# LightGCN scores: R^T over 125 partitions in natural stripes, one copy of X, later Q held back

## The edit

The stripes now begin every 32 items, the last being 29 wide, so that 125 rows hold a chunk in natural order. R^T is a host array of 125 rows per pair instead of 128, and its transfers, Z, di and PE's products over them use rows 0 to 124. The identity takes the place of the one-hot matrix, whose load goes. ScalarE no longer makes a second copy XN of the item features, since X is in natural order and serves both uses. POOL waits for Vs before it makes the bias and Q of tiles 4 to 15. The warm-up products write the column sums' bank in place of the transposes' bank.

```diff
-            sp.dma_start(spread[:, :], item_places).then_inc(s_spread, 16)
             for j in range(PAIRS):
-                sp.dma_start(RT[:, j, :, :, :], ratings_T[j]).then_inc(s_RT[j], 16)
+                sp.dma_start(RT[0:IC, j, :, :, :], ratings_T[j]).then_inc(s_RT[j], 16)
 
             for j in range(PAIRS - 2):
                 for s in range(2):
...
-            act.wait_ge(s_X, 1)
-            act.wait_ge(s_fw, 1)
-            nc.scalar.activation(XN[:, :], PB[B_X][:, 0:HALF], ACT.Identity, bias=FW[:, H:H + 1]).then_inc(s_XN, 1)
...
             biased(0, 0, 4)
+            pool.wait_ge(s_Vs, 2)
             biased(1, 4, 4)
             degrees_scaled(1)
             pool.wait_ge(s_sdeg, 2)
...
-            items = PB[B_X][:, 0:HALF]
-            nc.vector.tensor_scalar(XT[:, :].rearrange("p (c a r) -> p c a r", a=STRIPES, r=ONE),
-                                    bass.AP(items.tensor, items.offset,
-                                            [list(items.ap[0]), [IC, CH // 2], [STEP, STRIPES], [1, ONE]]),
-                                    FW[:, H:H + 1], None, ALU.add).then_inc(s_X, 1)
+            nc.vector.tensor_scalar(X[:, :], PB[B_X][:, 0:HALF], FW[:, H:H + 1], None, ALU.add).then_inc(s_X, 1)
...
-            nc.vector.tensor_tensor(Z[:, :, :].rearrange("p (b c) h -> p c b h", b=2),
-                                    PB[B_XT][:, 0:CH * H].rearrange("p (c b h) -> p c b h", b=2, h=H),
-                                    di[:, :].rearrange("p (b c) -> p c b", b=2).unsqueeze(3)
-                                    .to_broadcast([P, CH // 2, 2, H]), ALU.mult).then_inc(s_Z, 1)
+            nc.vector.tensor_tensor(Z[0:IC, :, :].rearrange("p (b c) h -> p c b h", b=2),
+                                    PB[B_XT][0:IC, 0:CH * H].rearrange("p (c b h) -> p c b h", b=2, h=H),
+                                    di[0:IC, :].rearrange("p (b c) -> p c b", b=2).unsqueeze(3)
+                                    .to_broadcast([IC, CH // 2, 2, H]), ALU.mult).then_inc(s_Z, 1)
             dve.wait_ge(s_DI, 1)
-            dve.wait_ge(s_XN, 1)
-            nc.vector.tensor_tensor(V1[:, :], PB[B_DI][:, 0:HALF], XN[:, :], ALU.mult).then_inc(s_V1, 1)
+            nc.vector.tensor_tensor(V1[:, :], PB[B_DI][:, 0:HALF], X[:, :], ALU.mult).then_inc(s_V1, 1)
...
             def warm(columns):
-                nc.tensor.matmul(PB[B_XT][:, 0:columns], zeros[:, :].to_broadcast([P, P]),
+
+                nc.tensor.matmul(PB[B_CS][:, 0:columns], zeros[:, :].to_broadcast([P, P]),
                                  zeros[:, :].to_broadcast([P, columns]), start=True, stop=True)
 
             def embed(k):
...
                 chunks = source.rearrange("p (k i) -> p k i", k=CH)
+                sums = PB[B_CS][:, 0:CH * ONE].rearrange("p (k r) -> p k r", k=CH)
                 for a in range(STRIPES):
-                    last = nc.tensor.matmul(PB[B_CS][ONE * a:ONE * a + ONE, 0:CH * ONE], ones[:, :],
-                                            chunks[:, :, STEP * a:STEP * a + ONE], start=first, stop=final)
+                    width = min(ONE, IC - ONE * a)
+                    last = nc.tensor.matmul(sums[ONE * a:ONE * a + ONE, :, 0:width], ones[:, :],
+                                            chunks[:, :, ONE * a:ONE * a + width], start=first, stop=final)
...
-                    last = nc.tensor.transpose(PB[B_XT][:, c * P:(c + 1) * P], XT[:, c * P:(c + 1) * P], ident)
+                    last = nc.tensor.transpose(PB[B_XT][0:IC, c * P:(c + 1) * P], X[:, c * IC:(c + 1) * IC], ident)
                 last.then_inc(s_XT, 1)
 
             def item_scales():
                 pe.wait_ge(s_di, 1)
-                pe.wait_ge(s_spread, 16)
                 for c in range(CH // 2):
                     for b in range(2):
                         k = CH // 2 * b + c
                         last = nc.tensor.matmul(PB[B_DI][H * b:H * b + H, c * IC:(c + 1) * IC],
-                                                di[:, k:k + 1].to_broadcast([P, H]), spread[:, :],
+                                                di[0:IC, k:k + 1].to_broadcast([IC, H]), ident[0:IC, 0:IC],
                                                 start=True, stop=True, skip_group_check=True)
                 last.then_inc(s_DI, 1)
 
...
-                        nc.tensor.matmul(bank[H * s:H * s + H, at:at + k * P], Z[:, c, :],
-                                         RT[:, first:first + k, c, s, :],
+                        nc.tensor.matmul(bank[H * s:H * s + H, at:at + k * P], Z[0:IC, c, :],
+                                         RT[0:IC, first:first + k, c, s, :],
                                          start=(g < 2 and c == 0), stop=False, skip_group_check=True)
...
-    ratings_T = np.zeros((8, 128, 6, 2, 128), dtype=ratings.dtype)
-    item_places = np.zeros((128, items // 6), dtype=ratings.dtype)
-    item_of = np.arange(items // 6)
-    stripe = np.minimum(item_of // 31, 3)
-    place = 32 * stripe + item_of - 31 * stripe
-    ratings_T[:, place] = by_tile.transpose(1, 4, 3, 2, 0)
-    item_places[place, item_of] = 1
+    ratings_T = by_tile.transpose(1, 4, 3, 2, 0)
```

More of the change, by code:

```diff
@@ L13, in lightgcn_scores @@
     small: bass.AP,
-    item_places: bass.AP,
     scores: bass.AP,
@@ L36, in lightgcn_scores @@
     ONE = 32
-    STRIPES, STEP = P // ONE, IC // 4
+    STRIPES = P // ONE
     FIRST, LATE = 2, TILES - 3
@@ L73, in lightgcn_scores @@
         EW = sb("EW", [P, PAIRS, 2, H])
-        XT = sb("XT", [P, CH // 2 * P])
-        XN = sb("XN", [P, HALF])
+        X = sb("X", [P, HALF])
         half_neg = sb("half_neg", [P, TILES])
@@ L83, in lightgcn_scores @@
         Q = sb("Q", [P, TILES, H])
-        spread = sb("spread", [P, IC])
         csum = sb("csum", [P, CH, ONE])
@@ L111, in lightgcn_scores @@
         s_grown, s_cs_mm, s_csum, s_cdeg = (sem(f"s_{n}") for n in ("grown", "cs_mm", "csum", "cdeg"))
-        s_spread, s_duEW_last, s_XN = sem("s_spread"), sem("s_duEW_last"), sem("s_XN")
+        s_duEW_last = sem("s_duEW_last")
         s_di, s_DI, s_Z = sem("s_di"), sem("s_DI"), sem("s_Z")
@@ L540 @@
     small[:, 257 + hidden] = np.tile(feat_b, 2)
-    arrays = {"ratings": ratings, "ratings_T": ratings_T, "weights_emb_T": weights_emb_T, "item_feat_T": feats.T, "small": small,
-              "item_places": item_places}
+    arrays = {"ratings": ratings, "ratings_T": ratings_T, "weights_emb_T": weights_emb_T, "item_feat_T": feats.T, "small": small}
     arrays = {name: np.ascontiguousarray(a) for name, a in arrays.items()}
```

## The program it belongs to

```python
U, I, F, H = (1000, 750, 128, 64)      # R has 2048 users x 750 items here
R = user_item_matrix
d_u = jnp.clip(1.0 + R.sum(axis=1), 1e-08) ** (-0.5)
d_i = jnp.clip(1.0 + R.sum(axis=0), 1e-08) ** (-0.5)
item_feats = item_feature_matrix @ feat_w + feat_b
fu = d_u[:, None] * user_emb
fi = d_i[:, None] * item_feats
support_u = d_u[:, None] * (fu + R @ fi)
support_i = d_i[:, None] * (fi + R.T @ fu)
user_out = support_u @ gcn_w + gcn_b
item_out = support_i @ gcn_w + gcn_b
return user_out @ item_out.T
```

## Where the time went without the edit

| | before |
|---|---|
| measured | 57.96 and 61.29 us, median 59.62 |
| profiled execution, its own time | 58.19 us |
| its span | 56.0 us |
| PE busy | 46.7 us, 83% |
| VectorE, ScalarE, POOL busy | 26.6, 28.0, 17.4 us |
| DMA | 19.84 MB, mean 354 GB/s |
| loads ahead of R^T without the one-hot matrix | 16 x 375 + 375 + 320 + 256 + 161 KB = 7.28 MB |
| R^T | 8 x 768 KB, issued from 11.8 to 19.0 us |
| stores | 13, from 32.4 us on |
| the largest wait of PE in its products over R (L382) | 2.6 us, for POOL's duEW |

### One profiled run, no edit

The page is one execution under the profiler, slowest core; times in us unless marked ns, Lnnn a source line. Parts: engine busy times, 40 slices in busy tenths (PEclk is TensorE's granted clock), DMA queues, the critical chain, the costliest instruction groups (busy, mean ns, idle before and its releaser), DMA issues.

```text
span 56.0 us, 1014 instructions
## 1 busy us (share of the span) xinstructions
PE 46.7 (83%) x371; PEld 25.6 (46%) x371; DVE 26.6 (48%) x41; ACT 28.0 (50%) x57; POOL 17.4 (31%) x37
## 2 busy tenths in 40 slices
PE   3999699759857699999999999999999999993000
PEld 3223583432323223556986465646564865750000
DVE  0000048994989985143795700592049329148000
ACT  4429009693999999800051801691069349157000
POOL 2000611538077676699999300000000000000000
PEclk9999999999999999999999999999999999999955
DMA  0699999999999999999999999999970997798970
GB/s 0 169 387 313 365 367 396 403 407 412 405 401 399 403 408 423 426 416 413 426 426 430 421 418 420 409 396 416 424 283 39 386 412 300 307 374 308 376 286 6
DMA packets 6052, 19.84 MB, mean 354 GB/s; under 512 B 800, under 2 KB 1696, under 8 KB 6048
## 3 DMA queue, kind: packets, MB, share of 16 engines
q1 hardware_dynamic: 5904, 19.59, 89.0%
q10 hardware_dynamic: 144, 0.19, 0.9%
HBM read 13.64 MB, written 6.14 MB: 353 GB/s over the span
## 4 chain that ended last, share of the span: by engine, by line
PE 55%; DMA 16%; SPq 11%; DVE 3%; issue 3%; POOL 2%; ACT 0%; POOLq 0%
PE PB L447 20%; PE PB L466 18%; DMA R<-ratings 16%; PE PB L382 10%; SPq L130 8%; DVE Y L352 3%; PE PB L432 3%; PE PB L391 3%; POOL du L237 1%; SPq L141 1%; PE PB L424 1%; SPq L138 1%; SPq L135 1%; SPq L134 1%; POOL duEW L243 1%
## 5 line engine op out<-in xcount | busy, mean ns | idle before, releaser
L179 ACT ACTIVATE Y<-R 128x750 f32<-128x750 f32 x16 | 13.3, 829 | 6.4 <-DMA R<-ratings 5.9
L352 DVE TENSOR_SCALAR Y<-PB,du 128x375 f32<-128x375 f32 x16 | 9.7, 609 | 11.7 <-PE PB L466 11.5
L382 PE MATMUL PB<-R,duEW 128*64 128x375 f32 x64 | 11.6, 489 | 2.7 <-POOL duEW L243 2.6
L447 PE MATMUL PB<-RT,Z 128*64 128x128 f32 (+1 forms) x144 | 11.7, 312 | 0.0
L196 ACT ACTIVATE Y<-PB,du 128x375 f32<-128x375 f32 x16 | 9.2, 574 | 3.2 <-PE PB L466 2.6
L447 PEld LDWEIGHTS PB<-RT,Z 128*64 128x64 f32 x144 | 8.5, 137 | 3.7 <-issue 2.1
L190 ACT COPY U<-PB 128x128 f32<-128x128 f32 (+1 forms) x6 | 1.8, 302 | 13.2 <-PE PB L432 13.2
L292 DVE TENSOR_TENSOR PB<-PB,R 128x750 f32<-128x750 f32 x8 | 7.6, 946 | 0.6
L382 PEld LDWEIGHTS PB<-R,duEW 128*64 128x64 f32 x64 | 4.0, 135 | 8.2 <-POOL duEW L243 4.8
L466 PE MATMUL PB<-Vo,U 64*128 64x375 f32 x32 | 6.8, 501 | 0.0
L466 PE MATMUL PB<-Vs,U 64*128 64x375 f32 x32 | 6.5, 482 | 0.0
(11 more groups left out here) (42 smaller groups left out, 28.5 us busy)
## 6 DMA issues: line engine op xcount, KB each, us to landing
RT<-ratings_T SPq DMA_DIRECT2D x8, 768.0 KB, 17.2
R<-ratings SPq DMA_DIRECT2D x16, 375.0 KB, 8.2
scores<-Y SPq DMA_DIRECT2D x6, 750.0 KB, 4.5
scores<-Y SPq DMA_DIRECT2D x5, 187.5 KB, 3.2
FT<-item_feat_T SPq DMA_DIRECT2D x1, 375.0 KB, 7.3
scores<-Y SPq DMA_DIRECT2D x1, 375.0 KB, 2.7
WET<-weights_emb_T SPq DMA_DIRECT2D x1, 320.0 KB, 4.5
WET<-weights_emb_T SPq DMA_DIRECT2D x1, 256.0 KB, 5.2
```

What stands on the lines that cost most here:

```text
L179: nc.scalar.activation(Y[:, t % 8 * ITEMS:(t % 8 + 1) * ITEMS], R[:, t, :], ACT.Identity, accum_out=rsum[:, t:t + 1]).then_inc(s_rsum, 1)
L352: nc.vector.tensor_scalar(scores_out(j, x, 1), PB[SLOTS[n % 3][1]][:, 0:HALF], du[:, 2 * j + 1:2 * j + 2], None, ALU.mult).then_inc(s_Y[1], 1)
L382: last = nc.tensor.matmul(PB[B_G][H * b:H * b + H, 0:HALF], duEW[:, t, :], R[:, t, b * HALF:(b + 1) * HALF], start=(t == 0), stop=(t == TI ...
L447: nc.tensor.matmul(bank[H * s:H * s + H, at:at + k * P], Z[:, c, :], RT[:, first:first + k, c, s, :], start=(g < 2 and c == 0), stop=False ...
```

## Timing with the edit

Slower: a run takes 47.6% more time than it did.

| | before | after |
|---|---|---|
| measured, median | 58.88 us (57.93 to 61.29) | 85.83 us (85.50 to 86.16) |
| profiled execution, its own time | 58.19 us | 85.76 us |
| its span | 56.0 us | 83.7 us |
| PE busy | 46.7 us, 83% | 53.3 us, 64% |
| DMA, mean rate | 354 GB/s | 235 GB/s |

The ratio after to before is 1.476, with a 95% interval of 1.469 to 1.482. The kernel became 27 us slower; the forecast was 86 us, range 81 to 90.

What follows compares the result with a forecast made beforehand. PE's chain was taken to bound the kernel before. After: loads to 20.9 us, R^T on five engines 46.7, stores 14.6 to 82.2, about 1.3 for completion and 2.2 of measured time beyond the span give 86 us, range 81 to 90.

Steps and rivals of the forecast that it cites:

- an uneven deal over all engines: Rival: R^T rows dealt seven or eight to each of 16 engines, 57.9 us, no change; within 2% was given 0.05.
- a penalty for the missing rows themselves: Rival in the 127-row run: an incomplete set of rows costs a fixed penalty whatever its divisors, 80 to 90 us; no chance given.
- What bounded the kernel before: Loads ahead of R^T at full DMA rate until about 21 us, then PE's chain of products and scores; R^T arrives early.
- An even deal over five engines: R^T transfers: 125 rows can't deal out evenly over 16 engines; the largest even deal is 5 engines with 25 rows each.
- R^T in 46.7 us, to 67.6 us: After loads end at 20.9 us, eight 750 KB transfers over five engines, 1.23 MB each at 26.3 GB/s, take 46.7 us.
- Stores behind it, 14.6 us, and 1.3 us for the last completion, to 83.5 us: Stores in R^T's queue put 384 KB behind it on these engines, 14.6 us to 82.2; the last completion adds about 1.3.
- PE's remaining groups hide under the stores: At the end of the kernel, PE's remaining groups were said to hide under the stores; no separate time given.
- The other parts of the change, -0.3 us: Compute side: XN, the one-hot load and a wider VectorE operation go, PE's products stay at 1.5 us per group; alone -0.3 us.

## Afterwards

### Why the prediction was right

The forecast was 86 us and 85.8 us were measured. The main cause of the 27 us is that a transfer of 125 rows runs on 5 of the 16 DMA engines. The count of packets shows it (130 per transfer: 125 rows and 5 completions), and so do the DMA share of 0.32 and the rate of 133 GB/s against 422 before. With the R^T transfers padded to 128 rows and all else of the change kept, the kernel took 58.3 us beside 58.6 us before the change (ratio 0.998, 0.992 to 1.004). With 127 rows, a prime number, the transfers ran on one engine (DMA share 0.06) and the kernel took 273.5 us. The rivals fall by the same runs: an uneven deal over all engines would have left 125 rows at 58 us, and a penalty for the missing rows themselves would have left 127 rows near 86 us.

The forecast, point by point:

- **What bounded the kernel before** was said to be PE's chain, with R^T arriving ahead of its use. It held: with 128 rows PE is busy for all of 22 to 30 us while the DMA brings R^T at 421 GB/s. R^T had little slack there: already with 126 rows, at 306 GB/s, one of PE's products had to start 2.7 us later, and the change took it to 133.
- **An even deal over five engines** was argued from packet counts: a 128-row transfer left 128 + 16 packets, and 125 has no divisor up to 16 but 5 and 1. The Trainium skill, "DMA: Bandwidth & Descriptors", section "Why a DMA increments its semaphore by 16 and not by 1", says that a transfer takes the largest number of engines up to 16 that divides the slowest dimension on both of its sides. The traces agree for five counts: a transfer of 125 rows left 130 packets, 126 left 140, 127 left 128, 128 left 144 and 112 left 128.
- **R^T in 46.7 us, to 67.6 us.** This took 1.23 MB on each of five engines at 26.3 GB/s. The last transfer landed at 67.8 us, and the rate per engine was 26.6. That an engine keeps its rate when it gets another number of rows was taken for granted, and here luck helped: with nine rows per engine (126 rows) it was 21.9 GB/s, and with seven (112 rows) 16.1.
- **Stores behind it, 14.6 us, and 1.3 us for the last completion, to 83.5 us.** The span ended at 83.7 us. The stores' shares on these five engines stood in the same queue behind all of R^T, so that their drain was added in full, although the other eleven engines had little to do (the whole DMA moved 133 GB/s until 45 us). From 76 to 83 us the DMA share is 0.31, five engines. The forecast had no row for the 1.3 us; in the trace the engines fall quiet between 82.4 and 82.8 us, 0.9 to 1.3 us before the end of the span.
- **PE's remaining groups hide under the stores.** They do: PE and the evictions are done at 72.5 us, 11 us before the end. PE's granted clock fell to 0.50 of full speed (1.2 of 2.4 GHz) between 40 and 50 us, after PE had run out of work at 38.0 us and waited 7.1 us for R^T, and rose back to 0.98 between 60 and 68 us; no part of the end waits for it. The 24 products of pairs 2 and 3 took 5.3 us at the lower level, where they took 2.8 before, but PE then still waited 2.9 us for the R^T of pairs 4 and 5, and it began the last group 0.14 us after its R^T had landed: the slow clock cost nothing.
- **The other parts of the change, -0.3 us.** With 128 rows the medians differ by 0.26 us in favour of the change, within the interval of no difference. One part shows in the trace: with POOL held back, VectorE's two writes of Vs took 0.85 us in place of 1.52 (one of them 1.08 before, while POOL was at work; the wait of POOL was not tried alone). It moves nothing, since the first scores with Vs started at 30.8 us before and Vs was there at 30.15. ScalarE's second copy of X does not stand in the chain of waits before either.
- **One thing was left out of the forecast without harm:** the queue itself stalled. Its R^T issues took until 44.3 us instead of 19.0, so the first store, ready at 38.7 us, was issued at 44.4. The store's share on the five engines would have waited behind R^T there anyway, and these engines set the end; that the stall cost nothing is argued from this, and no run took it away.

The sum came out because one resource, those five engines, was hardly idle from the start to the end; its bytes over its rate are the time: 0.455 MB of loads, 1.229 MB of R^T and 0.384 MB of stores are 2.07 MB, at 26.4 GB/s 78.3 us. Up to 10 us another 3.3 us are lost (285 GB/s on average, the first bytes only at 1.7 us, where 422 is full), and up to 20 us 0.4 us (404 GB/s): that is 82.0 of the span's 83.7 us.

### What to carry to other kernels

Count the engines that a transfer gets before its bytes: the number of rows should deal out evenly over all 16, and where the last rows are free, pad to 128, the only count tried here that kept the full rate. Three rows fewer took R^T from 422 to 133 GB/s. The packet count of the queue gives the number of engines at once, if the rows are known: packets minus rows is the number of completions, and 128 packets were 127 rows on one engine as well as 112 rows on 16. The DMA share of a stretch times 16 confirms it, but it doesn't tell the rate. Transfers queued later wait for the fullest engine, so one badly cut load also delays the stores behind it: the last of them were waited for 10.2 us here, and 3.3 us before.

### What the runs showed of the hardware beyond this

An even deal over many engines isn't enough. Per busy engine the rate was 26.4 GB/s with eight rows each (128 rows), 26.6 with 25 rows each on five engines, 21.9 with nine rows each on 14 engines (126 rows), and 16.1 with seven rows each on all 16 (112 rows), although all rows were 6 KB and the engines showed as busy throughout. For this reason 126 rows took 61.6 us at best and not the 58.6 expected, and 125 rows cut into 112 and 13 took 65.45 us and not 58.2: two expectations of mine that took the rate per engine as fixed. The 13-row piece is not what lowered the rate: without it, the 112 rows alone still came at 258 GB/s.

Why seven and nine rows are slower was not isolated. One reading is that engines get in each other's way where they write SBUF. The Trainium skill, "SBUF — State Buffer", section "Door 1: The DMA port swizzle", has 16 ports with eight partitions each on the DMA side of SBUF. The Trainium skill, "DMA: Bandwidth & Descriptors", section "The descriptor swizzle", has each engine of a 128-partition transfer write one port of its own. With seven or nine rows per engine that alignment would be lost, and both rates are lower. With 25 rows per engine it would be lost too, and there the rate per engine stayed at 26.6 GB/s; the reading then needs five engines to meet seldom, which no run here tests. Nor does any run tell it from a cause on the side that reads R^T.

The queue that issues transfers also stops when engines fall behind: single R^T issues took up to 12.1 us with five engines and 29.2 us with one, where they took 2.1 us at most before the change. In each case the issues behind them waited too. The rows of the R^T issues are (ns min/median/max, first and last start us) before, with 125 rows and with 127:

```profile
L146 SPq DMA_DIRECT2D RT<-ratings_T x8: 449/766/2077, 11.8 to 18.5; - x8
L142 SPq DMA_DIRECT2D RT<-ratings_T x8: 343/3774/12067, 10.9 to 32.2; - x8
L142 SPq DMA_DIRECT2D RT<-ratings_T x8: 346/29248/29248, 11.0 to 178.5; - x8
```
